# First stage of a two-layer graph kernel: W loaded by rows over two queues, products of two tiles ahead of the scores, scores' weights from 16-bit halves

**Profiler page.** One profiled execution on the slowest core, in us unless ns is written; L12 is line 12 of the kernel. 1 busy time (PEld: TensorE's weight loads), 2 busy tenths in 40 slices (PEclk: granted clock), 3 DMA queues, 4 the chain that ended last, 5 costly groups with the idle time before them and its releaser, 6 DMA issues.

```text
span 1036.9 us, 25214 instructions
## 1 busy us (share of the span) xinstructions
PE 1016.4 (98%) x10996; PEld 735.0 (71%) x10996; DVE 727.7 (70%) x1087; ACT 260.6 (25%) x523; POOL 111.9 (11%) x97
## 2 busy tenths in 40 slices
PE   7999899999999999999999999999999999999998
PEld 6555599999999999999998954444444444444443
DVE  5777699999999999999999989998211221121121
ACT  5888655642014010401002134443000000000000
POOL 2333100010000000000002045554100000000000
PEclk9999999999999999999999999999999999999999
DMA  6898599794000000001010045565211111111111
GB/s 215 285 301 289 167 279 269 218 259 120 2 35 2 13 25 3 35 2 35 2 43 22 12 123 151 152 153 136 71 61 41 41 52 50 41 41 61 41 41 40
DMA packets 81424, 101.92 MB, mean 98 GB/s; under 512 B 53184, under 2 KB 56368, under 8 KB 81323
## 3 DMA queue, kind: packets, MB, share of 16 engines
q1 hardware_dynamic: 77579, 93.60, 31.2%
q10 hardware_dynamic: 3744, 6.82, 1.8%
HBM read 74.36 MB, written 13.68 MB: 85 GB/s over the span
## 4 chain that ended last, share of the span: by engine, by line
PE 88%; DMA 6%; DVE 3%; issue 1%; ACT 1%; SPq 0%; ACTq 0%; DVEq 0%
PE ps L1476 28%; PE ps L1398 15%; PE ps L1396 14%; PE ps L1399 14%; DMA slots<-in_adj_dram 5%; PE ps L1300 5%; PE ps L1302 5%; PE ps L1301 5%; DVE work L1036 2%; ACT work L718 1%; PE ps L1345 1%; DMA work<-in_L_gnn_W_dram 0%; PE ps L1426 0%; PE ps L1287 0%; PE ps L1280 0%
## 5 line engine op out<-in xcount | busy, mean ns | idle before, releaser
L1036 DVE SCALAR_TENSOR_TENSOR work<-work,words,adjT 128x896 f32<-128x896 f32 (+1 forms) x364 | 426.8, 1212 | 14.0 <-PE ps L1399 9.9
L1476 PE MATMUL ps<-slots,adjT 128*128 128x512 f16 x1352 | 294.4, 379 | 0.0
L1476 PEld LDWEIGHTS ps<-slots,adjT 128*128 128x128 fp8e4 x1352 | 129.8, 96 | 164.5
L1396 PE MATMUL ps<-work 128*128 128x129 f16 x1352 | 236.1, 220 | 3.3 <-DVE work L1026 3.3
L1396 PE MATMUL ps<-slots,work 128*128 128x129 f16 x1352 | 234.9, 220 | 2.6 <-DVE work L1036 2.6
L1398 PE MATMUL ps<-work 128*128 128x129 f16 x1352 | 236.1, 223 | 0.0
L1399 PE MATMUL ps<-work 128*128 128x129 f16 x1352 | 236.1, 219 | 0.0
L1398 PE MATMUL ps<-slots,work 128*128 128x129 f16 x1352 | 234.8, 223 | 0.0
L1399 PE MATMUL ps<-slots,work 128*128 128x129 f16 x1352 | 234.8, 218 | 0.0
L1258 DVE SCALAR_TENSOR_TENSOR work<-ps,rcnt,work 128x512 f32<-128x512 f32 x26 | 19.5, 751 | 232.0 <-PE ps L1476 232.0
L1396 PEld LDWEIGHTS ps<-work 128*128 128x128 bf16 x1352 | 132.5, 98 | 4.0 <-issue 3.5
(11 more groups left out here) (137 smaller groups left out, 1018.9 us busy)
## 6 DMA issues: line engine op xcount, KB each, us to landing
slots<-in_adj_dram SPq DMA_DIRECT2D x25, 767.5 KB, 5.5
slots<-in_adj_dram SPq DMA_DIRECT2D x15, 896.0 KB, 5.2
aux<-in_adj_dram SPq DMA_DIRECT2D x10, 896.0 KB, 5.2
z_rows<-work ACTq DMA_DIRECT2D x26, 256.0 KB, 2.4
work<-z_rows SPq DMA_DIRECT2D x26, 256.0 KB, 2.7
aux<-in_x_dram SPq DMA_DIRECT2D x25, 256.0 KB, 4.3
work<-in_x_dram SPq DMA_DIRECT2D x25, 256.0 KB, 3.2
out_dram<-work SPq DMA_DIRECT2D x25, 256.0 KB, 2.0
```

What stands on the lines that cost most here:

```text
L1036: nc.vector.scalar_tensor_tensor(out=Pt[:, s, m0 * P:m1 * P], in0=R[:, r % 2, m0 * P:m1 * P], scalar=words[:, 1, h, i + s * Q:i + s * Q + ...
L1396: nc.tensor.matmul(acc(r, m), p_hi, high, start=(fst and m % TPB == 0), stop=False, skip_group_check=True)
L1476: ins = nc.tensor.matmul(ps[:, s, :], edges, y16[:, 0:H, j, part, :], start=(j == 0 and part == 0), stop=(j == NT - 1 and part == 1))
```

**Starting point.**

- time, median of 3 runs: 1039.52 us (1038.26 to 1039.71)
- profiled execution: its time / its span: 1038.73 / 1036.9 us
- PE busy: 1016.4 us (98%)
- DVE busy: 727.7 us (70%)
- ACT busy: 260.6 us (25%)
- granted TensorE clock, mean: 0.997

**Computes.**

```python
# layer 0
h = jnp.maximum(_layernorm(x, axis=-1), 0.0)
h = (h @ W).reshape(-1, H, OUT_F)                 # W is 512 x 512
attn_s = jnp.sum(h * a_self, axis=-1)
attn_n = jnp.sum(h * a_neighs, axis=-1)
scores = (attn_s.T[:, :, None] + attn_n.T[:, None, :]) * adj
scores = jnp.where(scores >= 0, scores, 0.2 * scores)
attention = jax.nn.softmax(jnp.where(adj > 0, scores, -9e15), axis=-1)
x = x + jnp.einsum('hij,jhf->ihf', attention, h).reshape(-1, H * OUT_F)
# layer 1
h = jnp.maximum(_layernorm(x, axis=-1), 0.0)
...
x = x + xi + jnp.where(cnt > 0, xj, 0)            # xj from at most 64 neighbours each
```

**Modification.** W is loaded by blocks of 128 rows (k), each in two pieces that turn its heads by one, blocks 0 and 1 from ScalarE's queue and 2 and 3 from SP's; before, it came by heads from SP's queue. The x tiles 0 and 1 are both loaded at the start. W's 16-bit halves are made block by block. The transposes of W go by row block; W transposed and a are held as high and low 16-bit halves, and `wa` is made by three 16-bit products for each block and head instead of one float32 product. The products h of tiles 0 and 1 are put ahead of `wa`, and the scores of both tiles behind it. ScalarE loads its table with an activation ahead of its first use. The memset of the ones columns goes behind the second sum on GpSimd.

```diff
--- before.py
+++ after.py
@@ -67,6 +67,7 @@
     EDGE_F8 = 2.0
     XS = 2048.0
     WS = 256.0
+    AS = 256.0
     YS = 128.0
     U_TOP = 100.0
     VS = 2.0 ** 22
@@ -149,7 +150,7 @@
             return view(flat_slots[:, 0, :], 0, n, dt=I32)
         W_raw = view(work, 0, KT, C)
         a_raw = work[0:2 * H, KT * C:KT * C + P]
-        wT_a = view(flat_slots[:, H - 1, :], 0, H, C)
+        wT16 = view(flat_slots[:, H - 1, :], 0, 2, KT, C, dt=F16)
         r_T = aux[0:H * NT, NP // 4:NP // 4 + P]
         hsum16 = view(work, KT * C, 2, KT, P, dt=F16)
         adj8_a = view(work, 4 * CW - NP // 4, NP, dt=U8)
@@ -214,7 +215,7 @@
         expd = view(aux, 2 * C + 2 * H * NT, 2, H, NT)
 
         hmean = sb("hmean", [P, C], F32)
-        aT = sb("aT", [P, 2 * H], F32)
+        aT16 = sb("aT16", [P, 2, 2 * H], F16)
         wa16 = sb("wa16", [P, KT, 2, 2 * H], F16)
         ident = sb("ident", [P, P], F32)
         ident_b = sb("ident_b", [P, P], BF16)
@@ -291,7 +292,7 @@
 
         s_x = [sem(f"x_loaded{s}") for s in range(2)]
         s_adj = [sem(f"adj_half{s}_loaded") for s in range(2)]
-        s_w0 = [sem(f"w0_head{h}_loaded") for h in range(H)]
+        s_w0 = [sem(f"w0_rows{k}_loaded") for k in range(KT)]
         s_av = sem("a_loaded")
         s_const = sem("consts_set")
         s_xpad = sem("x_pad_row_zeroed")
@@ -307,12 +308,16 @@
         s_hs0 = sem("hsum_zeroed")
         s_hsum = sem("hsum_added")
         s_at = sem("a_transposed")
-        s_atc = sem("aT_copied")
+        s_ath = sem("aT_high_done")
+        s_atl = sem("aT_low_done")
         s_wt0 = sem("w0_transposed")
-        s_wt0c = [sem("w0T_first_heads_copied"), sem("w0T_last_heads_copied")]
+        s_wth = sem("w0T_high_done")
+        s_wtl = sem("w0T_low_done")
         s_wa = sem("wa_product_done")
         s_wh = sem("w_high_done")
-        s_wl16 = sem("w_and_wa_parts_done")
+        s_wl16 = sem("w_low_done")
+        s_wah = sem("wa_high_done")
+        s_wal = sem("wa_low_done")
         s_cast = sem("adj_half_cast")
         s_xT = sem("x_transposed")
         s_hi = sem("hT_high_done")
@@ -435,6 +440,11 @@
                 for s in range(2):
                     body(i, s, i == 0 and s == 0, i == Q - 1 and s == 1)
 
+        def load_w0(eng, k):
+
+            eng.dma_start(W_raw[:, k, 0:C - FH], W[k * P:(k + 1) * P, FH:C]).then_inc(s_w0[k], HALVES)
+            eng.dma_start(W_raw[:, k, C - FH:C], W[k * P:(k + 1) * P, 0:FH]).then_inc(s_w0[k], HALVES)
+
         def early(i):
             return isinstance(i, int) and i == 0
 
@@ -462,10 +472,9 @@
                       .then_inc(s_adj[g], HALVES)
 
             def stage_a(i, s, first, last):
-                if not last:
+                if not last and not first:
                     ni, ns = nxt(i, s)
-                    if not first:
-                        sp.wait_ge(s_hn, i * 2 + s)
+                    sp.wait_ge(s_hn, i * 2 + s)
                     if is_last(ni, ns):
                         sp.wait_ge(s_xpad, 1)
                     load_x(ni, ns)
@@ -474,13 +483,11 @@
                 load_adj(i, 0, s)
 
             load_x(0, 0)
-            W_rows = W.rearrange("(k p) n -> p k n", p=P)
+            load_x(0, 1)
+            for k in range(2, KT):
+                load_w0(sp, k)
             for k, a in enumerate((a_self, a_neighs)):
                 sp.dma_start(a_raw[k * H:(k + 1) * H, :], a.rearrange("a h f -> (a h) f")).then_inc(s_av, HALVES)
-            for h in range(H):
-                hh = (h + 1) % H
-                sp.dma_start(W_raw[:, :, h * FH:(h + 1) * FH], W_rows[:, :, hh * FH:(hh + 1) * FH]) \
-                  .then_inc(s_w0[h], HALVES)
             in_pairs(sp, stage_a, peel=2)
 
             def load_r(r):
@@ -620,14 +627,15 @@
             nc.gpsimd.tensor_copy(ident_b[:, :], ident[:, :]).then_inc(s_const, 1)
             nc.gpsimd.memset(hsum, 0.0).then_inc(s_hs0, 1)
             pool.wait_ge(s_hs0, 1)
-            pool.wait_ge(s_wa, 1)
-            nc.gpsimd.memset(slots[:, 1:H + 1, :, FH:FA], 1.0).then_inc(s_ones, 1)
 
             def sum_h(i, s, first, last):
                 pool.wait_ge(s_hn, i * 2 + s + 1)
                 if not first:
                     pool.wait_ge(s_hsum, i * 2 + s)
                 nc.gpsimd.tensor_tensor(hsum, hsum, hn_a[:, s, :], ALU.add).then_inc(s_hsum, 1)
+                if early(i) and s == 1:
+                    pool.wait_ge(s_wa, 1)
+                    nc.gpsimd.memset(slots[:, 1:H + 1, :, FH:FA], 1.0).then_inc(s_ones, 1)
 
             in_pairs(pool, sum_h, stop=Q - 1)
 
@@ -723,6 +731,8 @@
                 act.wait_ge(s_xT, t + (base + 1))
                 if not early(i):
                     act.wait_ge(s_mm if base == 0 else s_yz, t - 1)
+                if base == 0 and isinstance(i, int) and i == 1:
+                    act.wait_ge(s_sc, t - 1)
                 _, hT16, bank = ln_buffers(base, s)
                 nc.scalar.activation(hT16[:, 0, :], bank, ACT.Copy, scale=XS).then_inc(s_hi, 1)
 
@@ -732,23 +742,35 @@
             a_used = [(s_xT, 0), (s_hsum, 0)]
 
             def stage_a(i, s, first, last):
-                hT_high(i, s, 0)
-                if not last:
+                if not early(i):
+                    hT_high(i, s, 0)
+                if not last and not first:
                     relu(*nxt(i, s), 0, x_src, a_used)
                 cast(i, s, 0, adj8_a)
                 if has_nxt2(i):
                     std_(i + 1, s, 0)
 
+            def w_part_high(k):
+                act.wait_ge(s_w0[k], 2 * HALVES)
+                nc.scalar.activation(W16[:, 0, k, :], W_raw[:, k, :], ACT.Copy, scale=WS).then_inc(s_wh, 1)
+
+            for k in range(2):
+                load_w0(act, k)
+            act.wait_ge(s_const, 3)
+            nc.scalar.activation(spare_a[:, :], eps[:, :], ACT.Sqrt, bias=eps[:, 0:1], scale=1.0)
             act.wait_ge(s_const, 7)
             std_(0, 0, 0)
             relu(0, 0, 0, x_src, a_used)
-            for h in range(H):
-                act.wait_ge(s_w0[h], HALVES)
-            nc.scalar.activation(W16[:, 0, :, :], W_raw, ACT.Copy, scale=WS).then_inc(s_wh, 1)
-            for h in range(H // 2, H):
-                act.wait_ge(s_wt0, h + 1)
-                nc.scalar.activation(wT_a[:, h, :], ps[:, 4 + h, :], ACT.Copy).then_inc(s_wt0c[1], 1)
             std_(0, 1, 0)
+            relu(0, 1, 0, x_src, a_used)
+            w_part_high(0)
+            hT_high(0, 0, 0)
+            for k in range(1, KT):
+                w_part_high(k)
+            hT_high(0, 1, 0)
+            for k in range(KT):
+                act.wait_ge(s_wt0, k + 1)
+                nc.scalar.activation(wT16[:, 0, k, :], ps[:, 4 + k, :], ACT.Copy, scale=WS).then_inc(s_wth, 1)
             in_pairs(act, stage_a, peel=2)
 
             act.wait_ge(s_hst, 1)
@@ -955,37 +977,53 @@
                 return xb[:, s, :]
 
             def stage_a(i, s, first, last):
-                if not first and not last:
+                if not last:
                     coefs(*nxt(i, s), 0)
                 hT_low(i, s, 0)
-                if not first:
-                    copy_half(*prv(i, s), 0, 0, s_g, s_gev)
+                copy_half(*prv(i, s), 0, 0, s_g, s_gev)
                 if has_nxt2(i):
                     variance(i + 1, s, 0, x_stats_src)
-                if not first:
-                    copy_scores(*prv(i, s))
-                    copy_h(*prv(i, s))
+                if isinstance(i, int) and i == 1 and s == 0:
+                    copy_scores(0, 0)
+                copy_scores(*prv(i, s))
+                copy_h(*prv(i, s))
+
+            def w_part_low(k):
+                dve.wait_ge(s_wh, k + 1)
+                nc.vector.scalar_tensor_tensor(out=W16[:, 1, k, :], in0=W_raw[:, k, :], scalar=WS, in1=W16[:, 0, k, :],
+                                               op0=ALU.mult, op1=ALU.subtract).then_inc(s_wl16, 1)
 
             variance(0, 0, 0, x_stats_src)
             coefs(0, 0, 0)
             dve.wait_ge(s_at, 1)
-            nc.vector.tensor_copy(aT[:, :], ps[:, 2, 0:2 * H]).then_inc(s_atc, 1)
-            for h in range(H // 2):
-                dve.wait_ge(s_wt0, h + 1)
-                nc.vector.tensor_copy(wT_a[:, h, :], ps[:, 4 + h, :]).then_inc(s_wt0c[0], 1)
+            nc.vector.tensor_scalar(aT16[:, 0, :], ps[:, 2, 0:2 * H], AS, None, ALU.mult).then_inc(s_ath, 1)
             variance(0, 1, 0, x_stats_src)
-            dve.wait_ge(s_wh, 1)
-            nc.vector.scalar_tensor_tensor(out=W16[:, 1, :, :], in0=W_raw, scalar=WS, in1=W16[:, 0, :, :],
-                                           op0=ALU.mult, op1=ALU.subtract).then_inc(s_wl16, 1)
+            dve.wait_ge(s_ath, 1)
+            nc.vector.scalar_tensor_tensor(out=aT16[:, 1, :], in0=ps[:, 2, 0:2 * H], scalar=AS, in1=aT16[:, 0, :],
+                                           op0=ALU.mult, op1=ALU.subtract).then_inc(s_atl, 1)
             coefs(0, 1, 0)
-
+            w_part_low(0)
```

(104 more changed lines are left out.)

**Outcome.** About level: a run takes 0.24% more time than it did.

| | before | after |
|---|---|---|
| median, us | 1037.78 (20 runs) | 1041.16 (20 runs) |
| range, us | 1034.47 to 1041.07 | 1036.74 to 1044.07 |
| profiled execution: time / span | 1038.73 / 1036.9 | 1040.00 / 1038.2 |
| mean granted TensorE clock of the profiled execution | 0.997 | 0.994 |

The kernel became slower: the ratio of the times is 1.0024, with a 95% interval of 1.0014 to 1.0034, some 2.5 us; the two medians are 3.4 us apart. Single executions of either kernel spread over about 7 us, so one profile is a sample. The two shown differ by 1.3 us.

The account below looks back on a forecast made before the run. It took the first stage to go by the chain of adjacency loads and casts, entered at the load the third cast frees. That cast moving from 24.47 to 23.3 us saves some 1.2 us: 1038.1 us, range 1036.0 to 1040.5.

Parts of the forecast that it names:

- step that the third cast comes at 23.3 us: First stage, third adjacency cast on ScalarE: from 24.47 to about 23.3 us, its relu still waiting for VectorE; some 1.2 us saved.
- not 13.6 us: First stage, first adjacency cast on ScalarE: forecast at about 13.6 us, 0.6 us earlier than before.
- The step that the change does nothing to the steady part, and can only bring its beginning forward: First stage's load-and-cast chain of adjacency halves: itself unchanged, only begins earlier; the rest of the program follows by as much.
- way to the slower side: Longer VectorE and ScalarE queues, weights waiting for all four splits: third cast at 27 us, time 1042.0 us; slower 0.14.
- the estimate of 1.5 to 3: TensorE, scores' weights: 48 small 16-bit products take 1.5 to 3 us in place of 6.62 us for 32 float32 products.
- its lead was not kept: Second adjacency cast near 17.8 us, 3.5 us earlier, mostly not kept: its half's next use comes only after the third cast.
- What a lead is worth in the end: Rest of the program after the first stage's steady part begins: should follow by the same amount, some 1.2 us.

**Why the prediction was wrong.**

It forecast 1.2 us less, most likely no change beyond 0.2%. Measured were about 2.5 us more (ratio 1.0024, 1.0014 to 1.0034; 3.4 us by the medians), and 1041.16 us lies above its range. The time of before that it had was 1039.52 us, the median of three executions; twenty gave 1037.78 us. That puts the forecast time 1.7 us too high for a reason apart from the change, so by the difference the forecast missed by more than the range shows.

**Main cause, shown by filling the waits.** In both profiles of the changed kernel TensorE's clock falls to one half (1.2 of 2.4 GHz) at about 25 us and stays there for some 6 us, which the profile of the kernel before does not have. Ahead of the fall TensorE worked little: over 20 to 24 us it was busy for 2.85 of 4 us, mostly with products of 2 to 16 columns and with transposes, and it paused for 1.15 us until the scores' weights were split and 1.27 us until tile 3 was normalised. The next h product, that of tile 2, then took nine of its eleven steps at 0.38 to 0.43 instead of 0.22 us, ScalarE waited 3.13 us and VectorE 2.93 us behind it, and the fifth adjacency cast came at 34.47 instead of 33.02 us. The chain of waits that ended last goes by that h product. Filling those waits with 14 products that nobody reads kept the clock at 1.00 and took the time from 1041.61 to 1038.79 us (ratio 1.0029 to 1.0003, intervals apart), and the chain then went by the loads from 27.37 us on, as in the kernel before. The Trainium skill, page "TensorE: Matmul & The Clock Gate", section "Part 1: The HAM clock gate", says that the clock has two states, 1.2 and 2.4 GHz, granted by how busy the array has been, and gives 426.7 and 215.7 ns from start to start for 512 columns; the traces agree, with 0.43 and 0.22 us.

A low clock does not cost time by itself. Of 57 executions of the kernel before that ran beside the variants, 31 had a mean clock of 0.996 or lower, as all of the changed kernel had, and they were not slower than the others (medians of 1037.92 and 1037.98 us on the two chips, against 1039.47 and 1039.68). Where their clock fell is not on record. In the changed kernel the half clock met a product that ScalarE and VectorE waited for and that lay on the chain, and that is where its cost is read.

**The prediction's step that the third cast comes at 23.3 us** was off: it came at 25.23 us in one profile of the changed kernel and 24.79 us in another. The step left out that the change puts the small loads of a behind W in the same queue. TensorE's first instruction, which waits for them, came at 8.22 us instead of 3.77, and VectorE's variance of tile 1 stands behind the copy of a, so the first cast was at 15.9 and not 13.6 us. With the loads of a ahead of W the first cast came at 14.46 us and the median was 1039.24 us, 2.4 us below the changed kernel (ratio 1.0013, 1.0001 to 1.0025). The low clock was still there in its trace, so by the medians this is a cost of its own; its size is uncertain, as the intervals overlap, and in that one trace the fifth cast was not earlier (34.13 us). With the waits filled, moving the loads of a ahead brought the third cast from 24.98 to 22.97 us and the median from 1038.78 to 1037.70 us.

**The step that the change does nothing to the steady part, and can only bring its beginning forward,** is the one that failed with the main cause. It took for granted that TensorE's steps have one price: the prediction put the pauses that the new order gives TensorE at nothing. They were followed by the half clock, and the stage came to go by its loads at 35.84 and 43.87 us in the two profiles, where it had done so from 26.41 us on. Of its way to the slower side, longer queues ahead of the third cast, only a part came true: that cast was 0.3 to 0.8 us late, far from the 27 us named, and in the traces the larger delay, 9.1 to 9.2 us from the third cast to the fifth instead of 8.6, came after it, where 7.0 us were enough with the waits filled.

**What was right.** The float32 products' 6.62 us did go: the 48 small ones took about 1.2 us in the changed kernel (19.89 to 21.10 us), less than the estimate of 1.5 to 3. The second cast did come earlier and its lead was not kept, as foreseen, but the lead was 1.2 to 1.4 us and not 3.5. With both causes taken away, a ahead and waits filled, the third cast came at 22.97 us (forecast 23.3) and the median was 1037.70 us beside 1038.67 us of the kernel before, 1.0 us less where 1.2 were forecast; that ratio, 0.9989 (0.9974 to 1.0004), is not clear of 1. That the third cast came so near the forecast is in part luck: in that execution the first h product ran at full pace from its first step, as it did not in the run with a ahead alone.

**What a lead is worth in the end** was forecast as the whole of it, and single profiles do not settle it. From the fifth cast to the attention's first product the eight profiles take 91.9 to 96.1 us, and from there to the end 910.2 to 912.5 us; so what sets the profiled times apart lies in the first stage, and as much of it behind the fifth cast as ahead of it (29.9 to 34.5 us). With both causes taken away a fifth cast 3.1 us earlier than in the kernel before became an attention 1.2 us earlier; with the waits filled alone, 1.1 us became 1.0.

**What stays open.** Whether the two costs simply add, and how much each is worth within 1 us. Putting tile 1's h product behind the weights gave 1040.51 us (1.0020, 1.0004 to 1.0036), no clear difference from the changed kernel. Its profiled execution kept the full clock over 24 to 34 us and had its fifth cast at 32.90 us, and still took 1042.27 us: it lost its time behind 54 us, in the part that goes by loads, with a half clock in part of 96 to 102 us. So an undisturbed clock at 25 us does not make every execution fast, and why the loads of that part spread so is not known.

**What to carry to other kernels.**

When a reordering pulls TensorE's large products forward, look at what it leaves behind: a stretch of short waits and tiny products can lower the clock for the next large product, and the price is paid by the engines that wait for that one. Follow small operands (here two loads of 2 KB) through their queue, since the first instruction of an engine may hang on them. A lead gained ahead of a part that goes by its loads may be worth less at the end than at its beginning (here 1.2 of 3.1 us in one profile, 1.0 of 1.1 in another), so do not count on the whole of it.

**What the runs showed of the hardware.**

- Idle TensorE is not free even off the path: 14 useless products of 512 columns, about 3 us of work in waits of some 3 us, made the kernel 2.8 us faster.
- The granted clock reads 1.00 from the start of every profile, yet the first large products were paced at half speed: in the kernel before, steps of 0.38 to 0.43 us until 20.55 us; in one execution with the loads of a ahead of those of W, the last slow step began at 14.84 us. The pace of equal products shows the clock where its column does not. How many slow steps there are at the first h product changed from one execution to another of the same kernel: four steps of 0.33 to 0.43 us in one execution of the filled kernel, none in another.
- The same section of the Trainium skill's page says that the number of slow products at the start varies between runs of one kernel, and the traces of the filled kernel agree.
- In the kernel before, a lower mean clock did not go with a longer time (1037.3 us on average at 0.994, six executions; 1039.4 us at 0.998, seven). Where a low stretch lies decides whether it costs.
